# A four-layer conditioned transformer on eight cores: a reworked head and order of steps, and at most four dummy matmuls in a gap

## The diff under test

The head is no longer fixed. Its steps are threads of the scheduler, with arrival times of their data (`ARRIVES`). Modulation is split in the first layer norm's two columns (`modulate 0`) and all others (`modulate 1`), and gate rows in four steps. The second half's first steps get a bonus in rank (`EARLY`), `AHEAD` goes from 0.04 to 0.06, and `MOST` from 14 to 4. All large loads go to one queue in the order of use, with x and the weights in two pieces, and with smaller semaphore groups; the 0/1 tensor `select` is loaded as a quarter and multiplied out on VectorE; the rope tables are loaded once instead of twice; GpSimd's blanking of the value tensors becomes a step after the layer norms; the mask's cast and scaling become one operation on ScalarE. In the window attention, the two blocks' scores come ahead of the transposes.

```diff
-AHEAD, QUEUE, SWITCH = 0.04, 1.5, 0.2
+AHEAD, QUEUE, SWITCH = 0.06, 1.5, 0.2
 LAST_MAXIMA = 0.3
-ASIDE = ("bias", "texp", "pick")
-FILL, MOST = 0.5, 14
+EARLY = 1.0
+ASIDE = ("bias", "texp", "pick", "wexp")
+FILL, MOST = 0.5, 4
...
+ARRIVES = {("stats", 0, 0, 0): 4.5, ("stats", 0, 1, 0): 6.5, ("modulate", 0): 5.5, ("project", 0, 0): 7.0,
+           ("select",): 7.5, ("ctx_keys", 0): 12.0, ("gates", 0): 12.0, ("gate_rows", 0): 17.5, ("modulate", 1): 21.0,
+           ("bias_rows",): 24.0, ("mask", 0): 27.0, ("ctx_masks",): 27.0}
...
+            if step[0] in ("stats", "norm", "turn", "project", "parts", "stack", "values") and step[1:3] == (0, 1):
+                rank -= EARLY
...
-    head = [(n, 0, g, 0) for n in ("stats", "norm") for g in range(G)]
-    head += [("warm", 7, 16), ("modulate",), ("turn", 0, 0, 0), ("project", 0, 0), ("gate_rows",)]
-
-    halves = [layer0_front(g)[4 - 2 * g:] + layer0_back(g) for g in range(G)]
+    halves = [layer0_front(g) + layer0_back(g) for g in range(G)]
...
-    masks = [("mask", k) for k in range(9)]
-    prepare = [("bias_rows",)] + prepare_steps(0) + [("gates", 1)]
+    masks = [("mask", k) for k in (0, 1, 3, 4, 5, 6, 7, 8)]
+    early = [("modulate", 0), ("select",), ("blank",)]
+    gating = [("gate_rows", 0), ("gates", 0)] + [("gate_rows", l) for l in (1, 2, 3)] + [
+        ("bias_rows",), ("gates", 1), ("ctx_masks",)]
+    late = [("modulate", 1)]
...
-    need(("parts", 0, 1, 0), ("mask", 0))
+    need(("blank",), ("norm", 0, 1, 0))
+    for g in range(G):
+        need(("turn", 0, g, 0), ("modulate", 0))
+        need(("turn", 0, g, 1), ("modulate", 1))
+        need(("stack", 0, g, 0), ("select",))
+        need(("values", 0, g), ("blank",))
+        need(("xscores", 0, g, 0), ("modulate", 1))
+    need(("wturn", 0, 0, 1), ("gate_rows", 3))
+    need(("stack", 0, 1, 0), ("modulate", 1))
...
+    need(("ctx_values", 0), ("gates", 0), ("bias_rows",), ("blank",))
     need(("mask", 3), ("ctx_values", 0))
-    need(("ctx_row", 0), ("parts", 0, 0, 3))
-    need(("mask", 1), ("parts", 0, 0, 3))
-    need(("top", 0, 0, 0), ("gates", 1))
+    need(("top", 0, 0, 1), ("gates", 1))
     need(("wturn", 1, 0, 0), ("wturn", 0, 1, 1))
-    need(("wsub", 1, 0), ("mask", 7))
+    need(("ctx_keys", 1), ("ctx_masks",))
...
-    s, seen = head, set()
+    s, seen = [("warm", 7, 12)], set()
...
-            sp.dma_start(xs[:, :, :], x.rearrange("(t p) c -> p t c", p=P)).then_inc(S["x_in"], 16)
-            for dst, src in ((COL[:, :], cols), (ident[:, :], ident_in), (ADA[:, 0:NMOD * C], ada_cols)):
-                sp.dma_start(dst, src).then_inc(S["first_in"], 16)
+            sp.dma_start(xs[:, 0:TG, :], x[:, 0:TG, :]).then_inc(S["x_in", 0], 16)
+            sp.dma_start(COL[:, :], cols).then_inc(S["first_in"], 16)
+            sp.dma_start(ADA[:, 0:2 * C], ada_cols[:, 0:2 * C]).then_inc(S["first_in"], 16)
+            sp.dma_start(W[:, 0, 0:3 * C], weights[0][:, 0:3 * C]).then_inc(S["front_w"], 16)
+            sp.dma_start(xs[:, TG:T, :], x[:, TG:T, :]).then_inc(S["x_in", 1], 16)
             for dst, src in ((ctxT[:, :], ctx_t), (ctxK[:, :], ctx_tok)):
-                sp.dma_start(dst, src).then_inc(S["early_in"], 16)
-            sp.dma_start(W[:, 0, :], weights[0]).then_inc(S["bulk_in"], 16)
-            sp.dma_start(select[:, :, :, :, :], select_in.bitcast(BF16)).then_inc(S["bulk_in"], 16)
+                sp.dma_start(dst, src).then_inc(S["rest_w"], 16)
+            sp.dma_start(W[:, 0, 3 * C:], weights[0][:, 3 * C:]).then_inc(S["rest_w"], 16)
+            for dst, src in ((ADAG, ada_gates), (GROWS, gate_rows.unsqueeze(0).broadcast_to([P, NGATE, C]))):
+                sp.dma_start(dst, src).then_inc(S["ada_gates_in"], 16)
+            sp.dma_start(ADA[:, 2 * C:], ada_cols[:, 2 * C:]).then_inc(S["ada_in"], 16)
+            sp.dma_start(BR[:, :, :], bias_rows.unsqueeze(0).broadcast_to([P, NBIAS, C])).then_inc(S["ada_in"], 16)
+            for dst, src in ((mword[:, :], mask1.unsqueeze(0).broadcast_to([P, NCW // 4])),
+                             (m2row[:, :], mask2.unsqueeze(0).broadcast_to([P, NC])),
+                             (ms32, mask_self), (ROPE[:, :, 1, :], rope)):
+                sp.dma_start(dst, src).then_inc(S["mask_in"], 16)
...
+            def select_():
+                dve.wait_ge(S["consts_in"], 16 * 2)
+                dve.wait_ge(S["first_in"], 16 * 2)
+                for pair in range(4):
+                    v.tensor_scalar(select[:, :, :, pair, :], bases, col("pairmask", pair), None, ALU.mult).then_inc(
+                        S["select_made"], 1)
```

More of the change, by code:

```diff
@@ L140, in cost_of @@
         c = [(PE, 0.6)] if step[1] > 3 else [(DV, 1.9), (PE, 0.6)]
+    if name == "mask" and step[1] == 0:
+        c = [(AC, 1.8)]
     if name == "mask" and step[1] == 1:
-        c = [(DV, 2.3)]
-    if name == "mask" and step[1] in (2, 4, 6):
+        c = [(DV, 2.5)]
+    if name == "mask" and step[1] in (4, 6):
         c = [(DV, 0.7)]
-    if name == "ctx_row" and step[1] == 0:
-        c = [(DV, 3.6)] + c[1:]
+    if name == "modulate" and step[1]:
+        c = [(PE, 3.3), (DV, 1.8)]
+    if name == "gate_rows" and step[1] < 3:
+        c = c[:2]
     if name == "ctx_row" and step[1] >= 2:
@@ L189, in in_order @@
 def in_order(threads, after):
-    left, table = remaining(threads, after), "exp"
+    left, table = remaining(threads, after), "silu"
     free, done, at, ready, order, idle = {}, {}, [0] * len(threads), [0.0] * len(threads), [], {}
@@ L202, in in_order @@
             queue = 0.0 if stages[0][0] == PE else QUEUE
-            start = max([ready[n], free.get(stages[0][0], 0.0) - queue] + [done[a] for a in after.get(step, ())])
+            start = max([ready[n], free.get(stages[0][0], 0.0) - queue, ARRIVES.get(step, 0.0)]
+                        + [done[a] for a in after.get(step, ())])
             if step[0] in FLOWING and len(stages) > 1:
@@ L306, in window_steps @@
         s += [(n, g, t) for n in ("wscores", "wmax", "wsub", "wexp")]
-        s += [("wturn", g, t, k) for k in range(2)]
-    return s + [("wvalues", g)]
+    return s + [("wturn", g, t, k) for t in range(TG) for k in range(2)] + [("wvalues", g)]
 def topk_steps(g):
@@ L352, in all_steps @@
     turns = [("xturn", 0, g, m) for g in range(G) for m in range(8)]
-    masks = [("mask", k) for k in range(9)]
-    prepare = [("bias_rows",)] + prepare_steps(0) + [("gates", 1)]
+    masks = [("mask", k) for k in (0, 1, 3, 4, 5, 6, 7, 8)]
[3 more added lines that the diff above has]
+    late = [("modulate", 1)]
+    prepare = [s for s in prepare_steps(0) if s != ("gates", 0)]
     for l in range(1, NL):
@@ L373, in all_steps @@
         need(("maxima", 1, 0, 0, None), ("values", 1, g))
-    need(("parts", 0, 1, 0), ("mask", 0))
+    need(("blank",), ("norm", 0, 1, 0))
[7 more added lines that the diff above has]
+    need(("stack", 0, 1, 0), ("modulate", 1))
+    for g in range(G):
+        need(("bias", 0, g, 0), ("ctx_values", 0))
+        need(("add", 0, g, 0), ("bias", 0, g, 0))
+        for t in range(TG):
+            need(("wturn", g, t, 0), ("wexp", g, t))
+    need(("gate_rows", 0), ("modulate", 0))
+    need(("ctx_values", 0), ("gates", 0), ("bias_rows",), ("blank",))
     need(("mask", 3), ("ctx_values", 0))
-    need(("ctx_row", 0), ("parts", 0, 0, 3))
-    need(("mask", 1), ("parts", 0, 0, 3))
-    need(("top", 0, 0, 0), ("gates", 1))
+    need(("top", 0, 0, 1), ("gates", 1))
     need(("wturn", 1, 0, 0), ("wturn", 0, 1, 1))
-    need(("wsub", 1, 0), ("mask", 7))
+    need(("ctx_keys", 1), ("ctx_masks",))
     need(("up", 0, 0, 0), ("wturn", 1, 1, 1))
@@ L412, in all_steps @@
             need(("xturn", l, 1, 0), ("xturn", l, 0, 7))
-    order, idle = in_order([picks, turns, halves[1], halves[0], cross_sides(1), cross_sides(0), prepare, masks, maxima, attends],
-                     after)
-    s, seen = head, set()
+    order, idle = in_order([early, late, gating, picks, turns, halves[1], halves[0], cross_sides(1), cross_sides(0), prepare, masks,
+                            maxima, attends], after)
+    s, seen = [("warm", 7, 12)], set()
     for start, pe_free, step, engine in order:
@@ L691, in _, with blank, gate_rows @@
             g_ = nc.gpsimd
-            for a, value in ((mhalf[:, :], -0.5), (ones[:, :], 1.0), (onesb[:, :], 1.0), (VA[0][:, :, :], 0.0),
-                             (VA[1][:, :, :], 0.0), (VX[:, :, :], 0.0)):
+            for a, value in ((onesb[:, :], 1.0), (mhalf[:, :], -0.5), (ones[:, :], 1.0)):
                 g_.memset(a, value).then_inc(S["base"], 1)
[L696 to L707, removed]
+            pool.wait_ge(S["base"], 3)
+            def blank():
+                for a in (VA[0][:, :, :], VA[1][:, :, :], VX[:, :, :]):
+                    g_.memset(a, 0.0).then_inc(S["base"], 1)
+                pool.wait_ge(S["base"], 6)
+                for s in range(2):
+                    for slot in range(2):
```

(85 more changed lines are left out.)

133 lines of the change are left out of this document (64 added, 69 removed).

## The program it belongs to

```python
m = jax.nn.silu(mod) @ w_ada + b_ada          # 9 chunks of 128: shift, scale, gate, three times
h = _ln(x) * (1 + sc_msa) + sh_msa
h = _self_attn(h, w_qkv, b_qkv, w_so, b_so)   # windows of 64 rows
x = x + h * g_msa
h = _ln(x) * (1 + sc_mca) + sh_mca
h = _topk_cross_attn(h, context, w_q, b_q, w_kv, b_kv, w_co, b_co)   # the 16 largest of 77 scores
x = x + h * g_mca
h = _ln(x) * (1 + sc_mlp) + sh_mlp
h = _swiglu(h, w_m1, b_m1, w_m2, b_m2)
x = x + h * g_mlp
```

## Baseline

| what | value |
|---|---|
| time, median of 3 runs | 602.87 us (598.5 to 608.29) |
| the profiled execution's own time | 607.78 us |
| its span (slowest core, core 1) | 606.0 us |
| spans of the eight cores | 590.1 to 606.0 us |
| mean granted TensorE clock of the cores | 0.834 (core 1) to 0.870 (core 0) |
| TensorE busy | 490.1 us, 81% of the span, 3465 matmuls |
| VectorE busy | 338.4 us, 56% |
| ScalarE busy | 246.9 us, 41% |
| GpSimd busy | 75.4 us, 12% |
| chain that ended last | PE 34%, issue 23%, DVE 11%, ACT 5%, POOL 3% |

### Profiler output for the unedited kernel

One profiled execution on the slowest core, in us unless ns is written; L12 is line 12 of the kernel. 1 busy time (PEld: TensorE's weight loads), 2 busy tenths in 40 slices (PEclk: granted clock), 3 DMA queues, 4 the chain that ended last, 5 costly groups with the idle time before them and its releaser, 6 DMA issues.

```text
span 606.0 us, 9178 instructions; the slowest of 8 cores (590.1 to 606.0 us)
## 1 busy us (share of the span) xinstructions
PE 490.1 (81%) x3465; PEld 239.9 (40%) x3465; DVE 338.4 (56%) x1125; ACT 246.9 (41%) x526; POOL 75.4 (12%) x92
## 2 busy tenths in 40 slices
PE   4576986588787796999999877799998977868786
PEld 1533554534455331233345543323335545322243
DVE  1158469949644668580167458868046636860262
ACT  0022426626612221456654442128784543308342
POOL 5033012334401000000000120001000010000000
PEclk8566588779888855899999997659799999658999
DMA  6920000000000000200000000020000000000000
GB/s 162 307 84 1 2 2 1 3 0 2 1 2 0 2 0 1 89 2 3 1 2 0 1 2 1 0 89 1 2 2 2 0 1 1 0 3 2 2 0 10
DMA packets 4674, 11.86 MB, mean 20 GB/s; under 512 B 1241, under 2 KB 2966, under 8 KB 3990
## 3 DMA queue, kind: packets, MB, share of 16 engines
q1 hardware_dynamic: 2838, 7.81, 4.0%
q10 hardware_dynamic: 1792, 3.46, 2.1%
HBM read 10.99 MB, written 0.13 MB: 18 GB/s over the span
## 4 chain that ended last, share of the span: by engine, by line
PE 34%; issue 23%; DVE 11%; ACT 5%; POOL 3%; DMA 0%; SPq 0%; ACTq 0%; POOLq 0%; DVEq 0%
PE PS L975 29%; PE PS L1221 2%; ACT room L958 2%; DVE minus_max_first_keys L1713 1%; POOL rstd L727 1%; DVE minus_max L1713 1%; DVE stats L1524 1%; DVE x_state L1621 1%; DVE hidden L1534 1%; PE PS L1171 1%; ACT L804 1%; ACT h_channels L791 1%; DVE k_stacked L1572 1%; POOL room_layer L766 1%; ACT room L791 1%
## 5 line engine op out<-in xcount | busy, mean ns | idle before, releaser
L958 ACT ACTIVATE room<-PS 128x512 f32<-128x512 f32 x160 | 86.9, 595 | 51.8 <-PE PS L975 49.3
L975 PE MATMUL PS<-ones_bf 128*128 128x512 bf16 x204 | 71.1, 463 | 4.0 <-DVE rope L1514 2.9
L975 PE MATMUL PS<-k_stacked,q_stacked 64*64 64x64 bf16 (+2 forms) x352 | 66.5, 333 | 8.2 <-DVE minus_max_first_keys L1713 3.3
L975 PE MATMUL PS<-room,values 128*32 128x256 f32 (+1 forms) x896 | 58.4, 358 | 4.0 <-issue 1.7
L975 PE MATMUL PS<-hidden,select 64*128 64x256 bf16 x384 | 43.5, 351 | 10.7 <-DVE hidden L1560 6.3
L727 POOL TENSOR_TENSOR rstd<-ve,minus_half 128x2 f32<-128x2 f32 x22 | 15.5, 706 | 271.8 <-DVE ve L1529 271.7
L1705 DVE CUSTOM_DVE_ANT_0 biased_scores<-PS,self_bias 128x512 bf16<-128x512 f32 x64 | 40.6, 687 | 12.4 <-PE PS L975 12.4
L975 PE MATMUL PS<-ctx_products,h_channels 128*128 128x308 f32 x112 | 41.3, 450 | 1.1 <-ACT h_channels L791 1.1
L975 PEld LDWEIGHTS PS<-k_stacked,q_stacked 64*128 64x128 bf16 (+1 forms) x352 | 17.4, 109 | 56.6 <-DVE minus_max L1705 15.1
L975 PE MATMUL PS<-q_stacked,k_stacked 64*128 64x256 bf16 x320 | 35.0, 291 | 5.4 <-ACT room L958 4.7
L791 ACT ACTIVATE room<-PS 77x512 f32<-77x512 f32 (+1 forms) x40 | 23.3, 591 | 32.5 <-PE PS L1221 18.2
(11 more groups left out here) (175 smaller groups left out, 797.3 us busy)
## 6 DMA issues: line engine op xcount, KB each, us to landing
weights<-in_weights SPq DMA_DIRECT2D x4, 1280.0 KB, 11.8
room<-in_ada_cols SPq DMA_DIRECT2D x1, 1024.0 KB, 17.5
rope<-in_rope ACTq DMA_DIRECT2D x2, 512.0 KB, 27.2
select<-in_select_in SPq DMA_DIRECT2D x1, 768.0 KB, 21.8
room<-in_ada_gates ACTq DMA_DIRECT2D x1, 704.0 KB
room_layer<-in_gate_rows ACTq DMA_DIRECT2D x1, 704.0 KB
out_bias<-in_bias_rows ACTq DMA_DIRECT2D x1, 640.0 KB, 27.4
x_state<-in_x SPq DMA_DIRECT2D x1, 256.0 KB, 9.8
```

The lines of the kernel that those rows point to most:

```text
L958: a_.activation(GP[:, n % 3, i, :], PS[:, BANK_B[g][(2 * grp + i) % 3], :], ACT.Exp).then_inc(S["b_exp"], 1)
L975: return t_.matmul(o, a, m, start=start, stop=stop, **kw)
```

## Forecast, written ahead of the run

The prediction took the kernel's start to be bound by arrivals, with DMA engines 0.96 busy in 15-30 us. From 602.9 us it subtracted 16 for the earlier start and 2 for dummies, giving 585 us, range 569 to 601.

## On the chip

New time over old: 0.9647, so faster.

The changed kernel takes 581.5 us (median of 4 runs, 580.22 to 582.18). The kernel before took 604.68 us beside it (median of 4 runs, 598.5 to 608.29). The ratio is 0.9647, with a 95% interval of 0.9564 to 0.973. That is faster by 3.5%.

What follows compares the result with a forecast made beforehand.

Steps and rivals of the forecast that it cites:

- 16 us for the earlier start: Start of the kernel: of the 23 us by which the selection matmuls start earlier, 16 us remain at layer 0's end.
- 2 us for dummies taken out: Whole kernel, TensorE: the cap of four removes a third of 204 dummies, 24 us of busy time, credited with 2 us.
- the selection matmuls would start near 17 us instead of 40.2 us: Layer 0's first half: by bytes ahead of it, projection near 12 us, then selection matmuls near 17, 23 us earlier.
- the loss that was forecast on the way: Layer 0: remaining modulation, gates and masks arrive near 30 us, needed by second-half selection and cross attention; 16 of 23 kept.
- the second half gains more than the first: Layer 0's second half, its projection starting at 55.75 us before: gains more than the first half's 23 us; no size given.
- the modulation columns, on which the forecast dwelt: Start of the kernel: one wait covering all of the first transfers holds silu_cond until 19.73 us; projection follows at 29.01.
- the layers after it are the same work: Layers behind layer 0: same work, so nothing is gained there beyond the 16 us kept at layer 0's end.
- The forecast's strongest way to the other side: TensorE without dummies: 60 us of matmuls fall to clock 0.50, 30 us on the chain, 615 us; chance of slower 0.10.

## Review

### Why the prediction came out near, and which of its steps were wrong

The forecast was 585 us, in a range of 569 to 601, and 581.5 us was measured. Its sum was 16 us for the earlier start and 2 us for dummies taken out. The first of these terms held in size, though two of its parts were off; the second was wrong; and a third was missing.

**The main cause: the first data arrive earlier, and the start is worth 18 us.** With the transfers put back on two queues in the old order, and all modulation columns waited for as one group, the changed kernel took 599.8 instead of 581.5 us. The forecast was that the selection matmuls would start near 17 us instead of 40.2 us, 23 us earlier, and that 16 us of this would be left at the end of layer 0. The 40.2 us are those of the slowest core, on which TensorE between 15 and 30 us also ran the first transposes and projection matmuls, from 26.9 us, beside the modulation columns. As the median of the eight cores the selection matmuls moved from 37.3 to 19.4 us, by 18.0 us. They start at 19.4 and not at 17 us, as the selection tensor is built on VectorE from 13.4 to 16.6 us and the split of q and k comes behind it. And the loss that was forecast on the way did not come: the first half's self attention ended 18.1 us earlier than before, and with the loads put back the end of layer 0 came 17.6 us later and that of layer 2 17.9 us. So 16 us came near 18 by luck: a lead taken too large met a loss that did not happen. That the second half gains more than the first hardly showed: its selection matmuls start 15.8 us earlier as the median, and its self attention ends 19.3 us earlier, the first half's 18.1 us.

What comes first does this, and not more data. In the first 30 us the two-queue version moved 131 and 315 GB/s in its two halves, 6.7 MB, and the one-queue version 224 and 261 GB/s, 7.3 MB. With two queues the matrix and the rows of the gates, which are needed later, landed at 7.2 and 11.4 us from the second queue, and the two columns that the first layer norm needs at 18.3 us instead of 4.7 us. The Trainium skill (DMA: Bandwidth & Descriptors, Issuing engines are not separate DMA queues) says that transfers issued by different engines run on the same 16 DMA engines and interleave; the trace agrees, with these landings and a DMA share of 0.98 between 15 and 30 us. The last arrival that held the first projection was that of the selection blocks, before the change as in the run with the loads put back, and not that of the modulation columns, on which the forecast dwelt. The order of the transfers, the second queue and the grouped waits were undone together; what each is worth was not tried.

**The missing term: the order of steps, 12 us with the cap at four.** The forecast gave nothing for what follows the head, "since the layers after it are the same work". The work on the data is the same, its order is not. With the scheduler's weight for the remaining path put back from 0.06 to 0.04, and nothing else, the kernel took 593.4 us. With the preference of the second half's first steps taken out as well it took 593.8 us, so the weight carries this gain and the preference, at the old weight, nothing that can be measured. One place of it is in the trace. At the end of layer 0 the second half is the late one, and with 0.04 the first half's rotary products for layer 1 stand ahead of it in VectorE's queue; its last feed-forward then takes 15.0 us instead of 12.5. Of these 2.5 us, 0.9 us is the later start of its up-projection, and 1.5 us is the stretch of that projection's first matmuls, at a granted clock of 0.59 instead of 1.00. Layer 0 as a whole ends 6.2 us later, the kernel 9.3 us later on the median core; the slowest core is 6.3 us behind the median core, against 1.9 us after the change. Where the other 3.7 us of layer 0 lie was not isolated; the old weight's list also has 11 dummies and 4 loads of ScalarE's function tables more.

**The wrong term: dummies.** The forecast credited 2 us for their removal. 90 of the 204 went, with 32.0 us of TensorE's busy time. Putting the cap of 14 back into the changed kernel gave 582.7 us (579.3 to 589.0), the same. Putting the cap of 4 into the kernel before made it slower by 2.1% (1.7 to 2.6%), 617.8 us. The forecast's strongest way to the other side, that TensorE's clock falls without dummies, was thus a real mechanism, of which it had the size too large (30 us). It is plainest in layer 3: with three dummies fewer in a gap, the granted clock of the cross attention was 0.82 instead of 1.00, and cross attention and feed-forward took 28.5 and 10.7 us instead of 23.9 and 9.4. The changed kernel pays these 6 us. With the cap of 14 it gets them back on two cores, which end near 569 us, but on six the clock falls all the same; four of these end at 576 to 578 us, and the slowest counts. Of the 90 dummies that are gone, the cap took 42 by the lists of steps if it comes first (204 to 162 in the old order) and 20 if it comes last (134 to 114 in the new one); the others went because the new order leaves fewer gaps.

**The whole account**, each step a measured pair: the cap of 4 in the old kernel +13.3 us (604.5 to 617.8), the rest of the change, without loads and constants of the order, -5.1 us (to 612.7), the loads -18.9 us (to 593.8), the order -12.3 us (to 581.5). What in the rest makes the 5 us was not tried. This is one path of several, and the cap and the order depend on each other: the cap costs 13.3 us in the old order and nothing in the new one. The old weight with a cap of 14 was not run. By the measured steps I estimate that the order is worth nothing there: with the cap at 14 the whole change gains 21.8 us (604.5 to 582.7), and loads and rest together came to 24.0 us on the path above (18.9 + 5.1); if they are worth as much there, nothing is left for the order. So the 12 us may in the main be that the new order does not lose by the cap what the old one loses. That the sum of the forecast came within 4 us is in part luck: on this path the order that it left out and the clock that it priced only as a risk nearly cancel.

A part of the time is also that the slowest core counts. Before, the cores ended layer 0 between 178.1 and 194.0 us and then ran layers 1 to 3 in nearly equal time; after, they end layer 0 between 160.5 and 163.9 us. In the two profiled executions the median core gained 21.7 us (598.25 to 576.55) and the slowest 27.6 us.

### What to carry to other kernels

When a start is bound by arrivals, issue the transfers in the order of first use and let each wait cover only what the step reads: here the two together were 18 of the 23 us that the change gained, and this lasted through the three layers behind it. A change of order has to be priced even where no work is removed: a constant of the scheduler was worth 12 us, shown with the cap of four alone. Where two chains share engines, look whether the early chain's next steps stand ahead of the late chain's last ones: here that place was 2.5 us. A cap on dummy work is not free: look up the granted clock of the stretch behind each gap before taking dummies out, and try the cap and the order of steps together, as one cost 13 us without the other.

### What the runs showed of the hardware

VectorE waited for a memset on GpSimd. After the change the blanking of the value tensors runs just when the second half is normalised; the two engines' rows from the timeline of the changed kernel:

```profile
8.94 0.60 DVE L1595 TENSOR_SCALAR hidden<-x_state,mv,rstd 128x128 f32<-128x128 f32 x2
...
9.87 3.60 DVE L1595 TENSOR_SCALAR hidden<-x_state,mv,rstd 128x128 f32<-128x128 f32 x2 [0.33 <-POOL rstd L775]
```

```profile
9.78 3.54 POOL L740 MEMSET values<- 128x2048 f32 x2
```

The same pair of instructions takes 0.60 us for the first half and 3.60 us for the second, and is done at 13.47 us, right after the two memsets (13.32 us). All eight cores show the same. With the scheduler's weight and its preference of the second half put back, the pair started at 11.47 us on core 1, into the second memset only, and ended at 13.44 us. The selection tensor waits behind it. The Trainium skill (SBUF — State Buffer, Who interferes with whom) says that VectorE in its two-port modes and GpSimd exclude each other for a whole instruction, and names tensor_scalar among the operations that can enter them; the trace agrees, with 3 us lost. What a later memset would give back was not tried.

A small cut in the dummies can act long after it. Ahead of the last layer's cross attention the kernel before has seven dummies in a gap, some 0.2 us each from start to start, and its granted clock stayed at 1.00 through the cross attention on all eight cores. With four of them (in the changed kernel TensorE then stood idle for 2.08 us behind them, before for 1.43 us) the clock fell to 0.5, the lower of its two levels, on all eight cores: for 10.2 us in the changed kernel, and for 10.2 us on five and 13.7 us on three cores of the kernel before with the cap of four. Seven dummies do not make it safe: with the cap put back to 14 in the changed kernel the clock stayed up on two cores, and fell for 6.8 or 10.2 us on the other six, which run the same instructions. What decides between the cores was not found.
